# Mode mixing on eight 64x32 parts of the array with repeated streaming, and turns along w by pairs of images

## What was changed

The 64x64 weight of a mode is split by its output columns into the real half and the imaginary half (`ri`), so that each matmul takes a 64x32 part of the array, and the order of the loops goes through all eight such parts in turn. There are twice as many matmuls. Each reads its eight images six times over (a broadcast operand) and writes 48 columns, the first eight in the mode's place and the other forty in the places of the next five modes, which write there later. The transposes along w are reordered so that both channel groups of images 0 and 1 come before those of images 2 and 3, the h transforms wait for the count that this order needs, and the banks of the h transforms' results are arranged by pairs of images.

```diff
+        REPEAT = 6
...
         def v_at(half, g, img):
 
-            return 4 * half + 2 * g + img // 2, HALF_KY * CH * (img % 2)
+            return 4 * half + 2 * (img // 2) + g, HALF_KY * CH * (img % 2)
+
+        U_ORDER = ((0, 0), (0, 1), (1, 0), (1, 1), (0, 2), (0, 3), (1, 2), (1, 3))
+        U_READY = (3, 4, 7, 8)
...
                         if half == 0:
-                            pe.wait_ge(u_kept, it * 8 + TILE_IMG + img + 1)
+                            pe.wait_ge(u_kept, it * 8 + U_READY[img])
...
                             at = OCT * (HALF_KX * y + x)
-                            for st in range(2):
-                                for odd in range(2):
-                                    ky, kx = HALF_KY * part + y, 2 * x + odd
-                                    rows, to = slice(64 * st, 64 * st + 64), slice(64 * odd, 64 * odd + 64)
-                                    mm = pe.matmul(PS[to, 2 * part + st, at:at + OCT], WS[rows, MODES * ky + kx, :], MB[rows, ky, :, kx], start=True, stop=True)
+                            for odd in range(2):
+                                for ri in range(2):
+                                    for st in range(2):
+                                        ky, kx = HALF_KY * part + y, 2 * x + odd
+                                        rows, to = slice(64 * st, 64 * st + 64), slice(64 * odd + CH * ri, 64 * odd + CH * ri + CH)
+                                        result = PS[to, 2 * part + st, at:at + REPEAT * OCT].rearrange("p (r b) -> p r b", b=OCT)
+                                        images = MB[rows, ky, :, kx].unsqueeze(1).broadcast_to([2 * CH, REPEAT, OCT])
+                                        mm = pe.matmul(result, WS[rows, MODES * ky + kx, CH * ri:CH * ri + CH], images, start=True, stop=True)
...
-                for group in range(GROUPS):
-                    for img in range(TILE_IMG):
-                        dve.wait_ge(u_mm, it * 8 + TILE_IMG * group + img + 1)
-                        frm = PS[:, 4 * group + img, :].rearrange("p (h c) -> p c h", h=32)
-                        dve.transpose(U[:, img, KEPT_CH * group:KEPT_CH * (group + 1), :], frm).then_inc(u_kept, 1)
+                for group, img in U_ORDER:
+                    dve.wait_ge(u_mm, it * 8 + TILE_IMG * group + img + 1)
+                    frm = PS[:, 4 * group + img, :].rearrange("p (h c) -> p c h", h=32)
+                    dve.transpose(U[:, img, KEPT_CH * group:KEPT_CH * (group + 1), :], frm).then_inc(u_kept, 1)
...
-                            frm = PS[:, bank + 2 * g, 0:2 * HALF_KY * CH].rearrange("p (b c k) -> p b k c", b=2, c=CH)
+                            frm = PS[:, bank + g, 0:2 * HALF_KY * CH].rearrange("p (b c k) -> p b k c", b=2, c=CH)
```

## The program it belongs to

```python
def spectral_conv(x, w1, w2):
    b, c, h, w = x.shape
    x_ft = jnp.fft.rfft2(x)
    out_ft = jnp.zeros((b, w1.shape[1], h, w // 2 + 1), dtype=x_ft.dtype)
    out_ft = out_ft.at[:, :, :M1, :M2].set(jnp.einsum('bixy,ioxy->boxy', x_ft[:, :, :M1, :M2], w1))
    out_ft = out_ft.at[:, :, -M1:, :M2].set(jnp.einsum('bixy,ioxy->boxy', x_ft[:, :, -M1:, :M2], w2))
    return jnp.fft.irfft2(out_ft, s=(h, w))
...
for i in range(LAYERS):
    x1 = spectral_conv(h, w1, w2)
    x2 = jnp.einsum('bchw,oc->bohw', h, conv_w[i]) + conv_b[i][None, :, None, None]
    h = x1 + x2
    h = jnp.transpose(h, (0, 2, 3, 1))
    h = layer_norm(h, ln_g[i], ln_b[i])
    if i < LAYERS - 1:
        h = gelu(h)
```

## Baseline

| | |
|---|---|
| time, median of 3 | 6594.41 us (6585.97 to 6605.61) |
| profiled execution, its own time | 6570.55 us |
| its span | 6568.8 us |
| mean granted clock of TensorE | 0.887 |
| PE busy | 5325.3 us (81%) |
| PEld busy (weight loads) | 3258.8 us (50%) |
| VectorE busy | 3341.7 us (51%) |
| ScalarE busy | 3600.9 us (55%) |
| mixing, L415 | 18432 records, 436.4 us busy, 51.3 us idle before them |

### One profiled run, no edit

How to read it: one execution, slowest core, us unless ns; L and a number is a source line. 1 busy time by engine, 2 the same in 40 slices (tenths; PEclk the granted TensorE clock), 3 DMA queues, 4 the chain that set the end, 5 groups by cost and what they waited for, 6 DMA issues and landing times. The chain is left out here.

```text
span 6568.8 us, 148845 instructions
## 1 busy us (share of the span) xinstructions
PE 5325.3 (81%) x62782; PEld 3258.8 (50%) x62782; DVE 3341.7 (51%) x4638; ACT 3600.9 (55%) x6044; POOL 262.2 (4%) x37
## 2 busy tenths in 40 slices
PE   4887987888788788788698788859999997568576
PEld 2672764675475466367276366523333332246322
DVE  6657566666656666665755666520000001666555
ACT  2646456465645555564645646546666665335343
POOL 0000000000000000000000000000000000000000
PEclk8888889789888888888888988989999999789799
DMA  2110110110110110101011010010000000020000
GB/s 86 42 56 30 60 57 31 45 45 27 60 59 27 60 52 35 60 31 56 31 60 57 31 59 33 25 34 2 2 2 2 2 2 1 1 31 4 1 1 15
DMA packets 47335, 215.58 MB, mean 33 GB/s; under 512 B 38112, under 2 KB 40352, under 8 KB 41120
## 3 DMA queue, kind: packets, MB, share of 16 engines
q1 hardware_dynamic: 46560, 204.39, 8.3%
HBM read 198.66 MB, written 6.98 MB: 31 GB/s over the span
## 5 line engine op out<-in xcount | busy, mean ns | idle before, releaser
L1010 ACT ACTIVATE E<-att_ps 128x512 f32<-128x512 f32 x1278 | 750.3, 593 | 343.6 <-PE att_ps L961 343.4
L357 PE MATMUL PS<-SQ,tab 128*128 128x512 f32 x1280 | 754.0, 680 | 179.3 <-ACT SQ L516 97.6
L455 PE MATMUL PS<-tab,TT 96*128 96x128 f32 x4096 | 791.3, 274 | 0.0
L454 PE MATMUL PS<-Z,conv_now 128*128 128x128 f32 x4096 | 790.1, 274 | 0.0
L454 PEld LDWEIGHTS PS<-Z,conv_now 128*128 128x128 f32 x4096 | 650.5, 190 | 200.1 <-issue 192.4
L973 PE MATMUL att_ps<-E,XB 64*64 64x512 f32 x5112 | 719.8, 603 | 25.0 <-ACT E L1010 17.8
L961 PE MATMUL att_ps<-queries,XP 64*64 64x512 f32 x5112 | 719.7, 592 | 23.6 <-issue 11.4
L579 DVE SCALAR_TENSOR_TENSOR Z<-PS,vecs_now,RS 128x512 f32<-128x512 f32 x640 | 478.4, 747 | 501.5 <-ACT RS L520 500.2
L455 PEld LDWEIGHTS PS<-tab,TT 96*128 96x128 f32 x4096 | 620.0, 191 | 0.0
L516 ACT ACTIVATE SQ<-PS,vecs_now 128x512 f32<-128x512 f32 x640 | 434.2, 681 | 253.5 <-PE PS L455 204.9
L291 ACT COPY Y<-PS 128x288 f32<-128x288 f32 x64 | 41.2, 643 | 881.4 <-PE PS L415 881.4
(11 more groups left out here) (246 smaller groups left out, 7376.7 us busy)
## 6 DMA issues: line engine op xcount, KB each, us to landing
WS<-in_spec SPq DMA_DIRECT2D x32, 4608.0 KB, 14.5
ZW<-in_pix SPq DMA_DIRECT2D x9, 4096.0 KB, 13.4
tpr<-in_tokprm SPq DMA_DIRECT2D x1, 2939.0 KB, 9.4
att<-XP SPq DMA_DIRECT2D x9, 256.0 KB, 4.0
mha_v<-att SPq DMA_DIRECT2D x8, 288.0 KB, 9.6
result<-H SPq DMA_DIRECT2D x1, 2240.0 KB, 12.0
hid<-in_txt SPq DMA_DIRECT2D x4, 308.0 KB, 3.9
hid<-TT SPq DMA_DIRECT2D x64, 16.0 KB
```

Source lines behind the costliest of these rows:

```text
L357: pe.matmul(PS[:, YB + v % VB, :], t("mean"), SQ[:, v % YB, :], start=True, stop=True).then_inc(var_done, 1)
L454: pe.matmul(block, conv[:, :], pixels(ZT, c)[:, HBLK * k:HBLK * k + HBLK, :], start=True, stop=False)
L455: mm = pe.matmul(block, TT[0:HBLK * KRI, g, 4 * j + k, :], table, start=False, stop=True)
L1010: act.activation(E[:, j % 4, :], ps[:, j % 4, :], ACT.Exp, accum_out=SUM[:, j, bass.ds(n, 1)]).then_inc(weighed, 1)
```

## Measured

The edit cost 6.5% of the run time.

The kernel became slower: 7029.4 us in the median of four runs against 6600.0 us, a ratio of 1.0648 (95% interval 1.0626 to 1.067). The profiled executions have spans of 7006.1 and 6568.8 us, 437.3 us apart.

A forecast was written before the change was run, and what follows sets the result against it. The prediction took one TensorE chain (turn, h transforms, mixing, transforms back, normalisation) to set the end. Gains of 3.6, 1.3 and 0.6 us, 5.5 a layer times 32 layers, make 176 us less: 6420 us, range 6320 to 6690.

The forecast's parts named there:

- Feeding the instructions: Mixing: feeding twice the instructions sets the pace, estimated 10 ns a record, 11.5 us a layer, 3.6 us less.
- The mixing of before ran in two pieces: Mixing before, 15.1 us: first piece 15.5 ns a record, second 27.9 at half clock, mostly loading weights, streaming only eight columns.
- The array's own work: Mixing: 48 columns against 32 of weight load make 10.5 ns a record, 5.2 at full clock, 6 us a layer.
- The streaming holds the clock: Transforms back after the mixing: at full clock 5.6 us instead of 6.9 at mean 0.81, 1.3 us less a layer.
- The turns by pairs: Before the h transforms: start after three transposes instead of five, 1.2 us earlier; after waits about 0.6 us a layer left.
- The other side: Slower case: mixing fed no faster than 15.5 ns a record plus gaps, about 25 us, end near 6850 us; slower, chance 0.26.

## Review

### Why the prediction was wrong

The forecast was 6420 us, a gain of 176 us; the measured median was 7029 us, a loss of 429 us.

**The main cause: the split doubles the instructions of the mixing, and TensorE gets them only as fast as they are brought in, some 27 ns for a weight load with its matmul. The mixing went from 487.7 to 1001.6 us, 380.0 of them idle.** Busy and idle time of the mixing added, in six kernels (each matmul is two records):

| mixing | records | us in all | ns a record | us of a burst of 128 |
|---|---|---|---|---|
| before: four parts, 8 columns | 18,432 | 487.7 | 26.5 | 3.6 (27.9 ns a record), mostly without gaps between |
| turns by pairs alone, mixing as before | 18,432 | 501.1 | 27.2 | 3.6 |
| four parts, 48 columns | 18,432 | 498.6 | 27.1 | 3.2 |
| the change: eight parts, 48 columns | 36,864 | 1001.6 | 27.2 | 2.1 |
| eight parts, 8 columns | 36,864 | 1002.5 | 27.2 | 1.4 |
| four parts, 48 columns, each matmul twice | 36,864 | 1044.2 | 28.3 | 3.25 |

The time follows the count of records: not the columns, not the size or number of the parts, not the clock (0.50 in most of the second and the fifth kernel's mixing, 1.00 in the third, fourth and sixth, in the layers read). The first two kernels have the same code in the mixing and are 2.7% apart, so differences of that size say nothing. In the last kernel the bursts nearly fill the beat. Bursts of 128 records start about every 3.7 us, and only the share of that time in which TensorE works differs. 128 records are 256 instructions, and the page counts 135 more instruction packets of 16.4 KB for the 36,864 more instructions. The trace shows that a packet's arrival ends each gap: all 260 gaps after the change end 1.2 to 1.6 us after such a packet ended, and the same holds in the other five kernels. The beat is three times in a row, in the median 1.1 us from the start of a burst to the next packet, 1.05 us for the packet and 1.4 us until the next burst, about 3.6 together. So one packet is under way at a time; what sets each of the three was not tried. The Trainium skill, Runtime: NRT & Kernel Launch, section "Instruction fetch mechanics", has instructions come in blocks of 16 KiB, 256 instructions, the next fetched while the present one runs, and calls the cost mostly hidden. This case agrees on the block and not on the cost: 380.0 us of waiting for issue after the change.

Point by point:

- *Feeding the instructions at an estimated 10 ns a record* (11.5 us a layer for the mixing): this step failed. No row stood behind the 10 ns; the fastest piece of before ran at 15.5 ns a record and was followed by a gap of 1.5 us. Measured: 27.2 ns a record, 31.3 us a layer in the mean. The nearest row of before, 377 records at 27.9 ns, would have given 1152 x 27.9 = 32.1 us, 17.0 more than the 15.1 before; less 1.3 and 0.6 for the two gains, times 32 and added to the 6594 us of before, that is 7078 us, 0.7% from the result.
- *The mixing of before ran in two pieces, and the second (377 records at 27.9 ns) went at the array's pace at half clock, so a better use of the array would shorten it.* Half right: this piece had no gaps in the layer read, but 27.9 ns a record is also the beat of the packets (128 records in 3.57 us). With 48 columns on four parts the clock was 1.00 throughout the layer read, and the mixing took 498.6 us, no less than the 487.7 before. The array was not the only limit; a second one lay right behind it.
- *The array's own work, 5.2 ns a record at full clock:* also too low, but it decided nothing. A burst runs at 16.4 ns a record after the change (2.1 us / 128), and at 10.8 ns with 8 columns at half clock.
- *The streaming holds the clock, so the transforms back start warm, 1.3 us a layer:* right, and more than that. 247.3 us fell to 183.7, 2.0 us a layer. With eight parts and the images streamed once they stayed at 245.7 us.
- *The turns by pairs give about 0.6 us a layer:* right. The h transforms gained 19.8 us over 32 layers, 0.62 each; the turns by pairs alone, with the mixing as before, gained 0.26% of the time (interval 0.13 to 0.38%).
- *The other side, "not fed faster than 15.5 ns a record, with a 1.5 us gap after every 200 records or so", 6850 us:* the right mechanism, still too cheap. The gaps come after every 128 records, because a packet and not a stock of 200 records is what is used up; in the layer shown the first 200 were at hand when the mixing began. It was held to be the less likely case.

With the weights left whole and the other two parts of the change kept, the kernel takes 6515.4 us, 1.46% less than before (1.29 to 1.62%). The split alone takes the ratio to before from 0.9854 to 1.0648 and turns a gain into a loss.

### What to carry to other kernels

Count the instructions of a stage of small matmuls before its array work: here a weight load with its matmul cost about 27 ns of feeding, in a stage of 1152 to 2304 instructions a layer, so a split into more, smaller parts of the array lost what it was to win. An idle time "<-issue" that returns after equal numbers of records, with the DMA engines otherwise idle, is the mark of it (here after every 128 records, 0.2 to 3.6 us long); a single such gap of 1.5 us in the layer of the kernel before was the warning, and that one too ended 1.4 us after an instruction packet did. Where the feeding set the pace, more columns in the same instructions cost nothing (1002.5 us of mixing with 8 columns, 1001.6 with 48), and they paid by keeping the clock up for the stage behind.

### What the runs showed of the hardware

- Instructions reached TensorE in steps of 256 about 3.7 us apart (medians of 3.7 us in the four kernels with 48 columns or eight parts), with the DMA engines at 2%. That is 14.5 ns an instruction, while inside a burst the engine took a weight load and a matmul in 10.8 ns (eight parts, 8 columns, half clock).
- Useless columns held TensorE's clock: with 48 columns the granted clock was 1.00 through the mixing in spite of gaps of 1.3 to 1.6 us in each 3.7 us, with 8 columns it fell to 0.50, on four parts almost without gaps and on eight parts with gaps of 2.1 to 2.6 us.
- On four parts, going from 8 to 48 columns did not hide behind the 64-column weight load: a burst ran at 24.8 ns a record at full clock, against 15.5 ns at a granted clock of 0.94 with 8 columns. How loads and streams share a part was not tried.
